# Four reorderings in the adaLN block's gather loop: gap products ahead of undo products, side products one tile earlier, evictions ahead of weighting, and row scaling in two bursts

## The chip, the cores and the metric

The kernel runs on one NeuronCore of one Trainium2 chip. It is one program with an instruction stream for each engine: TensorE (PE), VectorE (DVE), ScalarE (ACT), GpSimd (POOL) and SyncE (SP, which issues most of the DMAs). The engines meet only through semaphores, and each of them issues its instructions in the order in which they are written. The metric is the device time in microseconds (us); the figure quoted is the median of three runs.

## The reference

The input x is 16 sequences of 512 tokens with 128 channels. Both halves of the block are modulated by a condition vector.

```python
mod = silu(c) @ wmod                      # six vectors of 128 for each sequence
h = layernorm(x) * (1 + ca) + sa
x = x + ga * gather_conv(h)               # the first half
h = layernorm(x) * (1 + cb) + sb
x = x + gb * top2_of_8_experts(h)         # the second half
```

`gather_conv` computes for each token and each of 8 heads a period and a phase from `h @ wave_w.T`, takes 32 positions from them (`pos = token + phase + freq * taps`, clipped), reads the 16 channels of the head there with linear interpolation, and adds them up with weights. The weights are read from 64 bins per head (`h @ kernel_w.T`) by the distance of the tap. The result goes through `out_w`. The second half scores 8 experts for each token, takes the two best, and adds their gated two-layer outputs.

## The kernel before

The sequences are worked on in 8 pairs (`PAIRS`), with the 1024 tokens of a pair spread over 128 partitions and 8 "rounds" (`RES`, index r). A round has 8 heads (index h), and one head of one round is a tile T: 512 tiles in all, 64 for each pair. No gather is executed. Instead, the number of taps that lie below each grid point is made by matrix products, and the interpolation becomes a product with differences.

The path of a tile T through the engines is this. The number in brackets is the line in the kernel before.

- TensorE `gap_on(T)` [1004]: a 32-row by 512 product into one of four PSUM banks. It waits for `s_aw`, that is for `weighted(T-4)`, which frees the bank.
- ScalarE `gap(T)` [792]: a Relu in place in PSUM.
- TensorE `tile_on(T)` [1009] waits for that and adds a product; `undone_on(T)` [1013] adds another and closes the bank.
- VectorE `weighted(T)` [1325]: clamp and multiply with the bin weights into `aw`, in one instruction or two.
- TensorE `turn_tile(T)` [1019]: four transposes of `aw` into one of two PSUM banks (`ps_t`).
- The eviction to `att`: ScalarE `tile_evicted(T)` [800] for even h, VectorE `tile_evicted(T)` [1335] for odd h.
- TensorE `weigh` [1040]: the products with the differences of h, four heads at a time; `weigh_edges` [1050] and `turn_edges` [1026] treat the ends.

TensorE's loop works on two tiles at a time. For even h it issues what is called "the group" below: `tile_on` and `undone_on` of tiles T+2 and T+3, and `gap_on` of tiles T+4 and T+5. Then come `turn_tile(T)` and `turn_tile(T+1)`, and between and behind these the other work of that h. Tile T uses 32-row strip T modulo 4 of the array.

The units of `ps_t` are taken in turn from a fixed list (`unit_order`). A unit waits until the unit two places before it has been evicted.

A second PSUM bank (`side`) is used by one product at a time: the bins of a round [965] at h = 3, and once a pair or twice the waves [958], expert scores [1072], ranks [1081] and output products [1062]. VectorE reads the bank for each, and the next product waits for that read.

ScalarE also scales the layer-norm rows for POOL (`centred` [753], four 128-by-128 rows for each half of a pair): rows `hx` for the next pair in rounds 1 and 2, rows `hrow` of the pair before in rounds 2 and 3. POOL then modulates them (`first_norm`, `second_norm`).

After the loop (at about 945 us of the span) come the last expert choice, the expert layers over 135 slot tiles, and the sum of the two expert outputs. The change doesn't touch them.

Of the kernel before, what the change touches and what calls it, by code (L numbers as in the profile page):

```python
# [4 lines left out]
B, L, C = 16, 512, 128  # L5
HEADS, D, TAPS, BINS = 8, 16, 32, 64
P = 128
RES = 8
# [100 lines left out]
def build(nc, x, wave_wT, wave_b, kern_wT, kern_b, out_wT, w12T, w3T, gateT, cT, wmod,  # L109
          c_n, c_p, c_e, c_tok, c_ident, c_iota, c_tri, c_id, c_trash, c_tile, out):  # L110
    fp32, bf16, i32, u32 = mybir.dt.float32, mybir.dt.bfloat16, mybir.dt.int32, mybir.dt.uint32
    ALU, ACT, AX = mybir.AluOpType, mybir.ActivationFunctionType, mybir.AxisListType
# [5 lines left out]
    def by_head(ap):  # L118

        return ap.rearrange("p (d h) -> p h d", h=HEADS)  # L120
# [12 lines left out]
    with ctx:  # L133
# [378 lines left out]
        def _(pool):  # L512
# [35 lines left out]

            def first_norm(i, half):

                pool.wait_ge(s_c1, RES * (i - 1) + RES // 2 * (half + 1))
                pool.wait_ge(s_m1, 32 * i)
                last = modulated(hx, mb1[:, 1, :], mb1[:, 0, :], half)
                if half:
                    last.then_inc(s_h, 1)

            def second_norm(i, half):

                pool.wait_ge(s_c2, RES * i + RES // 2 * (half + 1))
                last = modulated(hrow[:, 0, :, 0:C], mb[:, 4, :], mb[:, 3, :], half)  # L560
                if half:
                    last.then_inc(s_gc, 1)
# [141 lines left out]
            i = PAIRS - 1  # L704
# [23 lines left out]
        def _(act):  # L728
# [9 lines left out]
                act.wait_ge(s_at, UNIT["ht", i, n] + 1)  # L738
                act.activation(ht[:, i % 2, 4 * n:4 * n + 4, :].rearrange("p r t -> p (r t)"), ps_t[UNIT["ht", i, n] % 2][:, :], ACT.Copy).then_inc(s_ev, 1)

            def centred(which, i, r):
                if r == 0:
                    act.wait_ge(s_in2 if which else s_in1, i + 1)
                    if which and i:
                        act.wait_ge(s_scat, 16 * TOP * RES * i)
                    elif which:
                        act.wait_ge(s_spare, 16 * SPARE)
                    else:
                        act.wait_ge(s_at, UNIT["ht", i - 1, 1] + 1)
                        act.wait_ge(s_hst, 32 * i)  # L750
                src = xo[:, r, :] if which else xc[:, i % 3, r * C:r * C + C].rearrange("p (h d) -> p h d", d=D)
                dst = hrow[:, 0, r, 0:C] if which else by_head(hx[:, r, :])
                act.activation(dst, src, ACT.Identity, bias=shift[:, which, r:r + 1], scale=rstd[:, which, r:r + 1]).then_inc(s_c2 if which else s_c1, 1)

            def waves(i):
                act.wait_ge(s_wv, i + 1)
# [70 lines left out]
            for T in range(NT):  # L827
                i, R, r, h = T // TILES, T // HEADS, T // HEADS % RES, T % HEADS
                last, more = i - 1, i + 1 < PAIRS
                if T + BANKS < NT:  # L830
                    gap(T + BANKS)
                if h % 2 == 0:
                    tile_evicted(T)
                if h == 1 and R + 1 < NR:
                    counted(R + 1)
                if h == 3:
                    edge_evicted(R, 0)
                if h == 3 and R:
                    copied(R - 1)
                if h == 5:  # L840
                    edge_evicted(R, 1)
                if i:
                    if 1 <= h + RES * (r - 2) <= RES:
                        centred(1, last, h + RES * (r - 2) - 1)
                    if r == 3 and h >= 6:
                        h2_turned(last, h - 6)
                    if (r, h) == (4, 5):
                        gap_tanh(last)
                if more:
                    if 1 <= h + RES * (r - 1) <= RES:  # L850
                        centred(0, i + 1, h + RES * (r - 1) - 1)
                    if r == 2 and h >= 6:
                        h_turned(i + 1, h - 6)
                    if (r, h) == (3, 3):
                        waves(i + 1)
                    if r == 4 and h >= 6:
                        params_turned(i + 1, h - 6)
                    if r == 5 and h >= 6:
                        params_turned(i + 1, h - 4)
                    if r == 6 and h >= 6:  # L860
                        steps_turned(i + 1, h - 6)
# [34 lines left out]
        def _(pe):  # L896
# [114 lines left out]
            def undone_on(T):  # L1011
                at, params = strip(T)
                nc.tensor.matmul(ps_s[T % BANKS][:, :], params, cn[at, 1, :], start=False, stop=True, skip_group_check=True).then_inc(s_n, 1)  # L1013
# [87 lines left out]
            for T in range(NT):  # L1101
                i, R, r, h = T // TILES, T // HEADS, T // HEADS % RES, T % HEADS
                last, more = i - 1, i + 1 < PAIRS
                if h % 2 == 0 and T + 2 < NT:
                    tile_on(T + 2)
                    tile_on(T + 3)
                    undone_on(T + 2)
                    undone_on(T + 3)
                    if T + BANKS < NT:
                        gap_on(T + BANKS)  # L1110
                        gap_on(T + BANKS + 1)
                turn_tile(T)
                if h == 1 and R:
                    weigh(R - 1, 1)
                if h == 1 and R + 1 < NR:
                    counts(R + 1)
                if h == 3 and R + 2 < NR:
                    bins(R + 2)
                if h == 3:
                    turn_edges(R, 0)  # L1120
                if h == 5:
                    weigh(R, 0)
                    turn_edges(R, 1)
                if h == 7:
                    weigh_edges(R, 0)
                    weigh_edges(R, 1)
                if i:
                    if (r, h) == (0, 7):
                        outputs(last, 1)
                    if r == 3 and h >= 6:  # L1130
                        h2_turned(last, h - 6)
                    if (r, h) == (4, 1):
                        scores(last)
                    if (r, h) == (5, 1):
                        ranks(last)
                if more:
                    if r == 2 and h >= 6:
                        h_turned(i + 1, h - 6)
                    if (r, h) == (3, 1):
                        waves(i + 1)  # L1140
                    if r == 4 and h >= 6:
                        params_turned(i + 1, h - 6)
                    if r == 5 and h >= 6:
                        params_turned(i + 1, h - 4)
                    if r == 6 and h >= 6:
                        steps_turned(i + 1, h - 6)
                if (r, h) == (6, 1):
                    outputs(i, 0)
            weigh(NR - 1, 1)
            outputs(PAIRS - 1, 1)  # L1150
# [53 lines left out]
        def _(dve):  # L1204
# [182 lines left out]
            for T in range(NT):  # L1387
                i, R, r, h = T // TILES, T // HEADS, T // HEADS % RES, T % HEADS
                last, more = i - 1, i + 1 < PAIRS
                if T + 2 < NT:  # L1390
                    weighted(T + 2)
                if h % 2:
                    tile_evicted(T)
                if h == 2 and R + 1 < NR:
                    edge_terms(R + 1)
                if h == 5 and R + 2 < NR:
# [196 lines left out]
```

## Time and profile before

| | us |
|---|---|
| median of three runs | 1313.72 |
| lowest, highest | 1312.75, 1317.72 |
| the profiled execution | 1317.72 |
| its span | 1315.8 |

| engine | busy us | share of the span |
|---|---|---|
| TensorE matmul | 1102.9 | 84% |
| VectorE | 844.3 | 64% |
| ScalarE | 801.1 | 61% |
| GpSimd | 592.7 | 45% |

Matmuls are pipelined and their ends are modelled, so a busy TensorE isn't one at its peak. The share over the span mixes the loop with the expert stage behind it. What an edit of the loop is worth is read from stretches within the loop.

In a timeline row stand the start, the duration of the merged instructions, the engine, the line and operation, what is written and read, and how many instructions are merged; the bracket gives the idle time before them and what ended it.

### The profile page before, as it was taken

To read this page: it belongs to the slowest core of one execution; us is meant where nothing else is said; L and a number is where in the kernel's file an instruction comes from. 1 tells how busy PE (TensorE), PEld (TensorE's weight loads), DVE (VectorE), ACT (ScalarE), POOL (GpSimd) and SP (SyncE) were. 2 spreads that over 40 slices of the span, in tenths; PEclk is the share of its full clock that TensorE was granted. 3 is DMA by queue.
4 is the path that set the end of the run, shared out by engine and by line. 5 is a ranking of instruction groups with operands and counts; after the bars stand their busy time and mean duration, and the time that the engine had idled before them with its cause. 6 is when DMAs were issued, how large, how long until landed. Compare 5 with 4: busy or idle time off the path is not lost.

```text
span 1315.8 us, 34896 instructions
## 1 busy us (share of the span) xinstructions
PE 1102.9 (84%) x11855; PEld 725.3 (55%) x11855; DVE 844.3 (64%) x2508; ACT 801.1 (61%) x1650; POOL 592.7 (45%) x838
## 2 busy tenths in 40 slices
PE   4799998998899899889989988999814999998930
PEld 2466665666666656656656665665512565565520
DVE  4477877686787778678777867787651333333336
ACT  2477785677678668767866776786501555555520
POOL 4233154356337435634743662442536455455420
PEclk9899999999999999999999999999956999999975
DMA  5646465456546545644654554554512532222247
GB/s 173 169 126 177 114 177 144 127 145 180 138 124 186 147 125 158 177 128 122 197 146 121 162 147 128 140 155 112 183 38 76 159 110 72 70 72 72 66 152 252
DMA packets 213179, 179.82 MB, mean 137 GB/s; under 512 B 147600, under 2 KB 183184, under 8 KB 212368
## 3 DMA queue, kind: packets, MB, share of 16 engines
q1 hardware_dynamic: 204336, 159.68, 44.5%
q0 software_dynamic: 8672, 17.92, 4.1%
q8 instruction: 101, 1.65, 0.5%
q14 instruction: 70, 0.57, 0.2%
HBM read 95.42 MB, written 82.12 MB: 135 GB/s over the span
## 4 chain that ended last, share of the span: by engine, by line
PE 66%; DVE 9%; issue 8%; POOL 7%; ACT 4%; DMA 4%; SPq 1%; DVEq 0%; POOLq 0%; ACTq 0%
PE ps L1019 14%; PE ps L1040 8%; PE ps L1166 8%; PE ps L1009 6%; PE ps L1026 5%; PE ps L965 4%; PE ps L1181 4%; PE ps L1013 3%; DVE aw L1325 2%; PE ps L1062 2%; PE ps L1050 2%; PE ps L1173 2%; ACT att L800 2%; DMA att<-y_scratch 2%; PE ps L1160 1%
## 5 line engine op out<-in xcount | busy, mean ns | idle before, releaser
L1325 DVE SCALAR_TENSOR_TENSOR aw<-ps,ks 128x64 f32<-128x64 f32 (+7 forms) x960 | 366.5, 433 | 210.2 <-PE ps L1013 172.4
L792 ACT ACTIVATE ps<-ps,f 128x512 f32<-128x512 f32 x512 | 342.6, 670 | 75.0 <-PE ps L1004 74.5
L1019 PE MATMUL ps<-ident,aw 128*128 128x128 f32 x2048 | 288.2, 281 | 23.0 <-ACT att L800 16.3
L1019 PEld LDWEIGHTS ps<-ident,aw 128*128 128x128 f32 x2048 | 220.5, 141 | 136.3 <-issue 116.9
L623 POOL COPY kn<-kn 128x256 f32<-128x256 f32 x64 | 25.4, 398 | 393.1 <-DVE kn L1309 386.8
L724 POOL DMA_INDIRECT y_scratch<-aw,idu x135 | 129.4, 958 | 128.9 <-ACT aw L884 127.7
L1335 DVE COPY att<-ps 128x512 f32<-128x512 f32 x256 | 174.1, 680 | 17.3 <-PE ps L1019 16.1
L800 ACT ACTIVATE att<-ps 128x512 f32<-128x512 f32 x256 | 152.3, 595 | 11.0 <-PE ps L1019 10.6
L807 ACT ACTIVATE att<-ps 128x512 f32<-128x512 f32 x128 | 76.5, 598 | 116.3 <-PE ps L1026 115.9
L592 POOL DMA_INDIRECT slot_scratch<-hrow,spotu x128 | 127.8, 998 | 38.8 <-issue 33.0
L871 ACT ACTIVATE ee<-ps 128x256 f32<-128x256 f32 x135 | 51.9, 384 | 152.6 <-PE ps L1166 152.6
L1485 DVE TENSOR_TENSOR aw<-ee,ps 128x256 f32<-128x256 f32 x135 | 56.8, 421 | 136.8 <-ACT ee L871 136.8
L1166 PE MATMUL ps<-kn,ee 128*128 x270 | 142.9, 611 | 0.1
L1040 PE MATMUL ps<-att,dl 128*32 128x128 f32 x4096 | 139.2, 277 | 0.3 <-DVE att L1335 0.3
L1009 PE MATMUL ps<-cn,ptt 32*128 32x512 bf16 x512 | 113.6, 390 | 5.4 <-ACT ps L792 5.4
L1040 PEld LDWEIGHTS ps<-att,dl 128*32 128x32 f32 x4096 | 104.6, 110 | 22.1 <-issue 21.6
L1004 PE MATMUL ps<-cp,ptt 32*128 32x512 bf16 x512 | 107.2, 391 | 3.8 <-DVE aw L1325 3.6
L1013 PE MATMUL ps<-cn,ptt 32*128 32x512 bf16 x512 | 107.1, 380 | 0.0
L965 PE MATMUL ps<-kw,ht 128*128 128x512 f32 x128 | 74.9, 669 | 29.5 <-DVE wv L1293 10.9
L1026 PEld LDWEIGHTS ps<-ident,ka 128*128 128x128 f32 x512 | 59.7, 145 | 64.7 <-issue 43.6
L1026 PE MATMUL ps<-ident,ka 128*128 128x128 f32 x512 | 84.1, 288 | 12.1 <-POOL ka L636 11.1
L1160 PE MATMUL ps<-ident,dl 128*128 128x128 f32 x135 | 38.3, 283 | 54.7 <-DMA dl<-slot_scratch 32.5
(177 smaller groups left out, 1652.5 us busy)
## 6 DMA issues: line engine op xcount, KB each, us to landing
k_scratch<-kn SPq DMA_DIRECT2D x64, 512.0 KB, 3.7
ka<-e_scratch SPq DMA_DIRECT2D x64, 512.0 KB, 3.5
ks<-k_scratch SPq DMA_DIRECT2D x128, 130.0 KB
e_scratch<-kr SPq DMA_DIRECT2D x128, 126.0 KB, 3.4
dl<-slot_scratch SPq DMA_DIRECT2D x135, 65.0 KB, 1.8
att<-y_scratch SPq DMA_DIRECT2D x16, 512.0 KB, 5.2
xc<-in_x SPq DMA_DIRECT2D x8, 512.0 KB, 6.6
h_scratch<-hx SPq DMA_DIRECT2D x16, 256.0 KB, 4.4
```

The lines of the kernel that those rows point to most:

```text
L592: pool.indirect_dma_start(out=slots[:, :], out_offset=bass.IndirectOffsetOnAxis(ap=spotu[:, k * RES + r:k * RES + r + 1], axis=0), in_=hro ...
L724: pool.indirect_dma_start(out=yscr[:, :], out_offset=bass.IndirectOffsetOnAxis(ap=idu[:, s:s + 1], axis=0), in_=yrow[:, y, :], in_offset=N ...
L792: act.activation(ps_s[T % BANKS][:, :], ps_s[T % BANKS][:, :], ACT.Relu, scale=f27[:, i % 2, r, h:h + 1]).then_inc(s_e, 1)
L800: act.activation(att[:, h, :], ps_t[UNIT["tile", T] % 2][:, :], ACT.Copy).then_inc(s_ev, 1)
L1009: nc.tensor.matmul(ps_s[T % BANKS][:, :], params, cn[at, 0, :], start=False, stop=False, skip_group_check=True)
L1013: nc.tensor.matmul(ps_s[T % BANKS][:, :], params, cn[at, 1, :], start=False, stop=True, skip_group_check=True).then_inc(s_n, 1)
L1019: last = nc.tensor.transpose(bank[:, j * P:j * P + P], aw[:, T % RING, j * P:j * P + P], ident[:, :])
L1026: last = nc.tensor.transpose(bank[:, k * P:k * P + P], ka[:, R % 2, QUAD * g + k, :], ident[:, :])
L1040: last = nc.tensor.matmul(ps_y[ROWS * k:ROWS * k + ROWS, g * P:g * P + P], dl[:, R // RES % 2, j, h, :], att[:, h, j * P:j * P + P], start ...
L1166: nc.tensor.matmul(ps_h[j % 2][:, :], xT[:, j % 2, :], w12[:, bass.ds(experts[j % 8] * (2 * FF), 2 * FF)], start=True, stop=True).then_inc ...
L1325: ins = nc.vector.scalar_tensor_tensor(dst[:, a:b, :], src[:, a:b, :], -TAPS * SCALE, rows(ks[:, R % 2, h, o:o + 1], [[0, b - a], [1, HP]] ...
L1335: nc.vector.tensor_copy(att[:, h, :], ps_t[UNIT["tile", T] % 2][:, :]).then_inc(s_dv, 1)
```

## The change

Nothing is computed in another way, and no instruction is added or removed. Four orders and some semaphore counts differ:

1. ScalarE's `centred` scales four rows at once, at h = 1 and h = 3 of rounds 1 (for `hx`) and 2 (for `hrow`), instead of one row at each of eight successive heads. The semaphores `s_c1` and `s_c2` count halves instead of rows, and GpSimd's waits are adapted.
2. TensorE's group has `gap_on` of T+4 and T+5 ahead of `undone_on` of T+2 and T+3.
3. TensorE's outputs, scores, ranks and waves come one head earlier: behind the first `turn_tile` of two instead of behind the second.
4. VectorE evicts tile T (odd h) ahead of weighting tile T+2.

```diff
 def first_norm(i, half):
-                pool.wait_ge(s_c1, RES * (i - 1) + RES // 2 * (half + 1))
+                pool.wait_ge(s_c1, 2 * i - 1 + half)
...
 def second_norm(i, half):
-                pool.wait_ge(s_c2, RES * i + RES // 2 * (half + 1))
+                pool.wait_ge(s_c2, 2 * i + half + 1)
...
-            def centred(which, i, r):
-                if r == 0:
+            def centred(which, i, half):
+                if half == 0:
...
-                act.activation(dst, src, ACT.Identity, bias=shift[:, which, r:r + 1], scale=rstd[:, which, r:r + 1]).then_inc(s_c2 if which else s_c1, 1)
+                for r in range(4 * half, 4 * half + 4):
...
+                    last = act.activation(dst, src, ACT.Identity, bias=shift[:, which, r:r + 1], scale=rstd[:, which, r:r + 1])
+                last.then_inc(s_c2 if which else s_c1, 1)
...
-                    if 1 <= h + RES * (r - 2) <= RES:
-                        centred(1, last, h + RES * (r - 2) - 1)
+                    if (r, h) in ((2, 1), (2, 3)):
+                        centred(1, last, h // 2)
...
-                    if 1 <= h + RES * (r - 1) <= RES:
-                        centred(0, i + 1, h + RES * (r - 1) - 1)
+                    if (r, h) in ((1, 1), (1, 3)):
+                        centred(0, i + 1, h // 2)
...
                     tile_on(T + 2)
                     tile_on(T + 3)
-                    undone_on(T + 2)
-                    undone_on(T + 3)
                     if T + BANKS < NT:
                         gap_on(T + BANKS)
                         gap_on(T + BANKS + 1)
+                    undone_on(T + 2)
+                    undone_on(T + 3)
...
-                    if (r, h) == (0, 7):
+                    if (r, h) == (0, 6):
                         outputs(last, 1)
...
-                    if (r, h) == (4, 1):
+                    if (r, h) == (4, 0):
                         scores(last)
-                    if (r, h) == (5, 1):
+                    if (r, h) == (5, 0):
                         ranks(last)
...
-                    if (r, h) == (3, 1):
+                    if (r, h) == (3, 0):
                         waves(i + 1)
...
-                if (r, h) == (6, 1):
+                if (r, h) == (6, 0):
                     outputs(i, 0)
...
+                if h % 2:
+                    tile_evicted(T)
                 if T + 2 < NT:
                     weighted(T + 2)
-                if h % 2:
-                    tile_evicted(T)
```

VectorE in round 6 of a pair, from the eviction of head 1 (before). `aw` is what `weighted` writes, `att` the evicted tile, `kr` the edge terms, `xo` the read of the side bank:

```order
L1335 COPY att<-ps4 128x512
L1325 SCALAR_TENSOR_TENSOR aw<-ps0,ks 128x384
L1325 SCALAR_TENSOR_TENSOR aw<-ps0,ks 128x128
L1343 SCALAR_TENSOR_TENSOR kr<-en,kd 128x504
L1350 TENSOR_TENSOR xo<-ps7,xc 128x512
L1325 SCALAR_TENSOR_TENSOR aw<-ps1,ks 128x384
L1325 SCALAR_TENSOR_TENSOR aw<-ps1,ks 128x128
L1335 COPY att<-ps5 128x512
L1325 SCALAR_TENSOR_TENSOR aw<-ps2,ks 128x384
L1325 SCALAR_TENSOR_TENSOR aw<-ps2,ks 128x128
L1325 SCALAR_TENSOR_TENSOR aw<-ps3,ks 128x384
L1325 SCALAR_TENSOR_TENSOR aw<-ps3,ks 128x128
```

The same place in the changed kernel (its lines are two higher):

```order
L1337 COPY att<-ps4 128x512
L1327 SCALAR_TENSOR_TENSOR aw<-ps3,ks 128x384
L1327 SCALAR_TENSOR_TENSOR aw<-ps3,ks 128x128
L1327 SCALAR_TENSOR_TENSOR aw<-ps0,ks 128x384
L1327 SCALAR_TENSOR_TENSOR aw<-ps0,ks 128x128
L1345 SCALAR_TENSOR_TENSOR kr<-en,kd 128x504
L1352 TENSOR_TENSOR xo<-ps7,xc 128x512
L1337 COPY att<-ps5 128x512
L1327 SCALAR_TENSOR_TENSOR aw<-ps1,ks 128x384
L1327 SCALAR_TENSOR_TENSOR aw<-ps1,ks 128x128
L1327 SCALAR_TENSOR_TENSOR aw<-ps2,ks 128x384
L1327 SCALAR_TENSOR_TENSOR aw<-ps2,ks 128x128
```

The odd tiles (banks `ps1` and `ps3`) have moved behind an eviction; the even ones keep their place.

TensorE at the start of head 2 of round 5, before. `cn` with gap_ready is `tile_on`, the next row `undone_on`, `cp` is `gap_on`, `aw` the transposes:

```order
L1009 MATMUL ps<-cn,ptt 128x512 [waits gap_ready] x2
L1013 MATMUL ps<-cn,ptt 128x512 x2
L1004 MATMUL ps<-cp,ptt 128x512 [waits weighted] x2
L1019 MATMUL ps<-ident,aw 128x128 [waits tile_evicted_by_vector,weighted]
L1019 MATMUL ps<-ident,aw 128x128 x3
```

And in the changed kernel:

```order
L1011 MATMUL ps<-cn,ptt 128x512 [waits gap_ready] x2
L1006 MATMUL ps<-cp,ptt 128x512 [waits weighted] x2
L1015 MATMUL ps<-cn,ptt 128x512 x2
L1021 MATMUL ps<-ident,aw 128x128 [waits tile_evicted_by_vector,weighted]
L1021 MATMUL ps<-ident,aw 128x128 x3
```

The wait for the weighting now stands ahead of the undo products.

ScalarE from head 1 of round 1, before (`en` is the counts' read, `hx` a scaled row):

```order
L784 ACTIVATE en<-ps 128x504
L753 ACTIVATE hx<-xc,shift,rstd 128x8x16
L792 ACTIVATE ps<-ps,f 128x512
L800 ACTIVATE att<-ps 128x512
L753 ACTIVATE hx<-xc,shift,rstd 128x8x16
L792 ACTIVATE ps<-ps,f 128x512
```

And in the changed kernel:

```order
L786 ACTIVATE en<-ps 128x504
L754 ACTIVATE hx<-xc,shift,rstd 128x8x16 x4
L794 ACTIVATE ps<-ps,f 128x512
L802 ACTIVATE att<-ps 128x512
L794 ACTIVATE ps<-ps,f 128x512
```

Four rows now stand ahead of the Relu of head 6's tile instead of one.

## Rows read from the trace of the kernel before

**Rows 1.** The page's shares of the chain that ended last, by engine.
```profile
PE 66%; DVE 9%; issue 8%; POOL 7%; ACT 4%; DMA 4%; SPq 1%; DVEq 0%; POOLq 0%; ACTq 0%
```

**Rows 2.** Stretches: length, busy of PE, PEld, DVE, ACT, POOL; TensorE clock, DMA, GB/s.
```profile
200.00:900.00 700.00, 645.76 (x8131) 429.32 (x8132) 530.66 (x1517) 505.10 (x953) 341.99 (x506) 0.99 0.55 147
559.00:565.00 6.00, 5.06 (x29) 2.62 (x28) 3.74 (x16) 2.03 (x4) 1.77 (x3) 0.72 0.54 96
```

**Rows 3.** Groups by line, 200 to 900 us: busy, mean | idle before, releasers.
```profile
L1019 PE MATMUL ps<-ident,aw 128*128 128x128 f32 x1576 | 220.5, 280 | 19.1 <-ACT att L800 13.9 <-DVE att L1335 4.8 <-DVE aw L1325 0.4
L965 PE MATMUL ps<-kw,ht 128*128 128x512 f32 x99 | 57.4, 662 | 25.9 <-DVE wv L1293 9.7 <-DVE xo L1350 6.1 <-DVE cell L1357 6.0
L1026 PE MATMUL ps<-ident,ka 128*128 128x128 f32 x392 | 63.9, 287 | 4.5 <-POOL ka L636 4.4
```

**Rows 4.** Timeline, round 7 of the fifth pair, heads 0 to 6.
```profile
602.63 1.09 PE L1019 MATMUL ps<-ident,aw 128*128 128x128 f32 x8
...
605.52 1.10 PE L1019 MATMUL ps<-ident,aw 128*128 128x128 f32 x8
605.62 0.76 DVE L1325 SCALAR_TENSOR_TENSOR aw<-ps,ks 128x448 f32<-128x448 f32 x2 [0.88 <-PE ps L1013]
606.29 0.67 DVE L1343 SCALAR_TENSOR_TENSOR kr<-en,kd 128x504 f32<-128x504 int32 x1
606.89 0.75 DVE L1325 SCALAR_TENSOR_TENSOR aw<-ps,ks 128x448 f32<-128x448 f32 x2
607.55 0.68 DVE L1335 COPY att<-ps 128x512 f32<-128x512 f32 x1
608.38 1.09 PE L1019 MATMUL ps<-ident,aw 128*128 128x128 f32 x8
```

**Rows 5.** Timeline, the last transposes of round 6 and their eviction.
```profile
600.34 0.63 PE L1019 MATMUL ps<-ident,aw 128*128 128x128 f32 x4 [0.40 <-ACT att L800]
601.01 0.69 DVE L1335 COPY att<-ps 128x512 f32<-128x512 f32 x1 [0.58 <-PE ps L1019]
```

**Rows 6.** Timeline, transposes of heads 6 and 7 of round 7, and the next.
```profile
611.54 1.09 PE L1019 MATMUL ps<-ident,aw 128*128 128x128 f32 x8
614.02 1.09 PE L1019 MATMUL ps<-ident,aw 128*128 128x128 f32 x8
```

**Rows 7.** Timeline of the end of round 0, which has output products.
```profile
508.14 1.06 PE L1019 MATMUL ps<-ident,aw 128*128 128x128 f32 x8 [0.17 <-DVE att L1335]
509.73 2.02 PE L1062 MATMUL ps<-owg,yt 128*64 128x128 f32 x32
511.70 0.39 PE L1004 MATMUL ps<-cp,ptt 32*128 32x512 bf16 x2
511.91 0.38 PE L1013 MATMUL ps<-cn,ptt 32*128 32x512 bf16 x2
512.22 1.09 PE L1019 MATMUL ps<-ident,aw 128*128 128x128 f32 x8
512.39 0.66 ACT L792 ACTIVATE ps<-ps,f 128x512 f32<-128x512 f32 x1 [2.44 <-PE ps L1004]
```

**Rows 8.** Timeline of round 1 from head 2: ScalarE with scaled rows.
```profile
515.11 1.09 PE L1019 MATMUL ps<-ident,aw 128*128 128x128 f32 x8
515.17 0.61 ACT L753 ACTIVATE hx<-xc,shift,rstd 128x128 f32<-128x128 f32 x1
515.57 0.70 ACT L792 ACTIVATE ps<-ps,f 128x512 f32<-128x512 f32 x1
516.20 0.59 ACT L800 ACTIVATE att<-ps 128x512 f32<-128x512 f32 x1
516.67 0.62 ACT L753 ACTIVATE hx<-xc,shift,rstd 128x128 f32<-128x128 f32 x1
518.36 1.09 PE L1019 MATMUL ps<-ident,aw 128*128 128x128 f32 x8
```

**Rows 9.** Timeline: the wait for the side bank in round 6.
```profile
593.66 1.12 PE L965 MATMUL ps<-kw,ht 128*128 128x512 f32 x2 [1.01 <-DVE xo L1350]
```

More of the change, by code:

```diff
@@ L750, in centred @@
                         act.wait_ge(s_hst, 32 * i)
-                src = xo[:, r, :] if which else xc[:, i % 3, r * C:r * C + C].rearrange("p (h d) -> p h d", d=D)
-                dst = hrow[:, 0, r, 0:C] if which else by_head(hx[:, r, :])
-                act.activation(dst, src, ACT.Identity, bias=shift[:, which, r:r + 1], scale=rstd[:, which, r:r + 1]).then_inc(s_c2 if which else s_c1, 1)
+                for r in range(4 * half, 4 * half + 4):
+                    src = xo[:, r, :] if which else xc[:, i % 3, r * C:r * C + C].rearrange("p (h d) -> p h d", d=D)
+                    dst = hrow[:, 0, r, 0:C] if which else by_head(hx[:, r, :])
+                    last = act.activation(dst, src, ACT.Identity, bias=shift[:, which, r:r + 1], scale=rstd[:, which, r:r + 1])
+                last.then_inc(s_c2 if which else s_c1, 1)
             def waves(i):
```

## The prediction

> **What bounds the kernel now.** I read the page's chain first: two thirds of it are TensorE [rows 1]. The chain covers the whole span, so the next view is the busy time within the loop, over 700 us of it. TensorE is busy for 645.8 us of 700, VectorE for 530.7 and ScalarE for 505.1 [rows 2]. TensorE bounds the loop, and about 54 us in 700 are all that a better order could give it back. The groups by line say for what it waits: 25.9 us ahead of the bins product, which needs VectorE to read the side bank, 19.1 us ahead of the transposes, mostly for a bank that ScalarE or VectorE has yet to evict, and 4.5 us ahead of the edge transposes [rows 3].
>
> Then the timeline, which shows the beat. From one pair of transposes to the next it takes 2.89 us at head 0, 2.86 us at head 2 and 3.16 us at head 4 of round 7 [rows 4, 6], and 2.48 us at head 6 [rows 6]. The other engines have a lead in it. VectorE weights two tiles while TensorE transposes, and evicts only then: at head 2 it starts tile 4 0.10 us after the transposes, does the edge terms, tile 5, and the eviction at 607.55 [rows 4]. Tile 5 is finished at 607.64, 0.2 us ahead of the point where TensorE's next group (about 0.5 us ahead of 608.38) asks for it. So there is little lead to give away where the edge terms stand in the way.
>
> **Part 4, eviction ahead of weighting.** The odd tile's weighting now stands behind an eviction that can't start before the odd transposes are done. The chain from one start of transposes to the next becomes: the transposes 1.09 and 0.04 to the eviction (0.67 after the start of a single one of 0.63 [rows 5]); the eviction 0.60 until the next instruction starts (I take the edge terms' step, 606.29 to 606.89, since the durations are 0.68 and 0.67 [rows 4]); the weighting 0.75; 0.06 for the semaphore (an estimate: VectorE's and ScalarE's first instructions behind a product start 0.04 to 0.10 us after it [rows 4, 5]); then the gap product and, beside it, the undo product, 0.31 to the next transposes (511.91 to 512.22 [rows 7]). The sum is 2.85 us, a floor that wasn't there. Until now the same wait stood behind the undo products and VectorE was a tile ahead.
>
> Round by round, against what the trace shows now:
> - Head 0 to 2: 2.89 now, 2.85: nothing. In round 1 VectorE first adds the output products to x, one more step of 0.60: 0.10 + 0.67 + 0.60 = 1.37 until the eviction, so 3.09, or +0.20.
> - Head 2 to 4: the edge terms are in front, again 1.37, so 3.09 against 2.86: +0.23. In rounds 3 to 6 TensorE waits for the side bank there anyway (1.01 us in round 6 [rows 9]), which hides it; in rounds 1 and 2 the bursts below do. Rounds 0 and 7: 0.46.
> - Head 4 to 6: 3.16 covers 2.85.
> - Head 6 to 0: only the edge products (0.6) stand behind the last transposes. Round 7: 2.85 against 2.48, +0.37. Rounds 2 to 6 have another unit between and behind the transposes: from the last transposes 0.67 + 0.60 + 0.75 + 0.06 + 0.31 = 2.39 against 602.63 - 600.34 = 2.29 [rows 4, 5]: +0.10 each, 0.50. Round 1: nothing, since it waits for ScalarE today.
> - Where VectorE has statistics, periods or choices to do beside this (rounds 0, 3, 4, 7) the rows show no price. Below it is 0, where its idle time (0.88 [rows 4]) takes it, above 0.4 at each of four places. I take 0.15 each, 0.6, nearer to the idle time's answer.
>
> **Part 3, side products one tile earlier.** The wait ahead of the bins (25.9 us) doesn't move. VectorE's read stands behind the weighting of tile 4, which starts when the undo product of tile 4 ends, and both keep their place: 0.10 + 0.67 + 0.60 and the read come after the group wherever the product was. So part 3 gives nothing there. It costs cover. In round 0 the output products take 1.96 us (509.73 to about 511.69 [rows 7]) behind the last transposes. Moved between them, they leave only the edge products to cover the floor: 0.56 + 1.96 + 2.39 = 4.91 against 512.22 - 508.14 = 4.08 [rows 7], +0.83. In rounds 3 to 6 there are also weigh and count products behind the transposes: (0.56 + 2.39) = 2.95 against 2.89, +0.06 each, 0.24.
>
> **Part 2, gap products ahead of undo products.** In the rows the gap product already starts 0.21 us before the undo product that is queued ahead of it (511.70 and 511.91 [rows 7]); they use other strips of the array. Taken literally the edit gives nothing, and it puts the undo products behind the wait for the odd tile's weighting, which the 0.31 above contains. But ScalarE, idle for 2.44 us, starts on the gap product 0.30 us after its drawn end (512.09), close behind the undo product's end at 512.29 [rows 7], so the drawn start may be early. The Trainium skill (TensorE: Matmul & The Clock Gate, Step-by-step: what each phase is for) says that only weight loads are pulled ahead and matmuls stay in program order. By that rule the edit gives ScalarE its Relu 0.2 us earlier; the late start agrees with the rule, the drawn start doesn't. I take 0, as ScalarE isn't what TensorE waits for in most groups [rows 3]; the rival below takes the other.
>
> Parts 2 to 4 for a pair: 0.20 + 0.46 + 0.37 + 0.50 + 0.60 + 0.83 + 0.24 = 3.2 us, times 8 pairs, 26 us.
>
> **Part 1, bursts on ScalarE.** A scaled row takes 0.40 from its start to the next instruction's (515.17 to 515.57), a Relu 0.63, an eviction 0.47 [rows 8]. In round 1 today: row, Relu of tile 6, eviction, row, Relu of tile 7. With four rows first: 515.17 + 1.60 + 0.63 + 0.47 = 517.87 for the Relu of tile 7, which takes 0.70, then 0.06 and 0.52 from group to transposes (511.70 to 512.22 [rows 7]): 519.15 against 518.36, +0.8. The burst at head 3 delays in the same way the eviction of head 4, whose bank the second edge unit needs, and the next Relus: I take +0.9. In round 2 the first burst lies beside a wait for GpSimd's edge column (most of the 4.5 us of [rows 3], 0.7 a pair), and costs nothing; the second again +0.9. Against it stands the end of round 1, where the spread rows make TensorE wait for ScalarE (a part of the 13.9 us [rows 3]): -0.3. That is 2.3 us for each of 7 pairs, 16 us. Rows back to back aren't in the trace: the step can't be below 0.40 by much, and at most it is the duration, 0.61, which adds 0.63 to each burst and 13 us to the three that show.
>
> **The sum.** 26 + 16 = 42 us. The profiled execution took 1317.72 us (a span of 1315.8 and 1.9 around it), so it would be 1360; it is the slowest of the three runs, 4.0 above their median, so on the median's scale I predict 1355. The loop alone changes; the 370 us behind it stay.
>
> **Rivals.**
> - *Slower by the clock too.* In the stretch at 559 us the granted clock was 0.72 of full [rows 2]. It lies between the two levels, 1.2 and 2.4 GHz, so about 3.4 of the 6 us were at the lower level, a loss of 1.7 us. Just before it, TensorE did small score products and waited for the side bank. If each of the 21 burst waits brings such a dip, that is 36 us more: 1391. Against it: rounds 1 and 2 have dense work around the waits, and the 1.01 us wait of [rows 9] had no such effect. Chance 0.10.
> - *No change.* The new waits take the place of old ones: TensorE has 54 us of waiting in 700 already, and VectorE's and ScalarE's idle time (24% and 28% of the loop) could absorb both delays. It needs the floor of 2.85 to be 0.2 to 0.3 too high, so that only the round-0 case shows, and the bursts to drain. 1314, within 6. Chance 0.08.
> - *Faster.* The Relu comes 0.2 us earlier in all 255 groups, and VectorE's eviction 0.6 us earlier. What that can remove is TensorE's wait for those two engines ahead of the transposes, 13.9 + 4.8 us in 700 [rows 3], or 24 us over the 910 us of the loop: 1290. It decides if the odd weighting is never asked for before it is there, which needs more than 2.85 us in nearly every beat. The beats of 2.48 and 2.86 speak against it. Chance 0.07.
>
> **Chances and range.** 0.5% (6.6 us) is about what a measurement of this kernel tells from no change. My own case has 0.75: slower, by 2% to 5%. With the clock case slower has 0.85, no change 0.08, faster 0.07. The low end takes half of 26 us and a third of 16, less some 10 us of the faster case's gain: 1322. The high end takes the longer step (13), the hidden burst shown (6), 0.4 at each VectorE place (8) and a third of the clock's dips (12): 1394. The range leaves the faster case out, and most of no change.
>
> **What would show it.** On the beat: 2.85 to 2.9 us between transposes at head 6 of round 7, with the gap product (its new line two higher) waiting for the weighting; the group's own idle time ahead of gap products up from near nothing to some 10 to 20 us in the loop. On the round-0 end: 4.9 instead of 4.1 us. On the bins: the idle time still near 26 us in 700. On ScalarE: four rows in a row at 0.40 and TensorE's `tile_on` or edge transposes waiting behind them in round 1. VectorE's wait for the undo products should grow. The prediction is wrong if the beat at head 6 stays near 2.5, or if the bins' wait falls by more than a half, for then part 3 works by a path that I don't see.

## The result and the profile after

The changed kernel takes 1356.08 us (median of four, 1352.61 to 1356.72) against 1313.68 us in the same comparison. The ratio is 1.0311, with a 95% interval of 1.0284 to 1.0339: slower by 3.1%, or 41 us (the two medians are 42.4 us apart). 1355 us was predicted. The profiled execution took 1353.92 us; the one before took 1317.72, so the two traces are only 36 us apart, and the rows below can show no more than that.

From the profile's page after, its span and busy times, and the same 700 us of the loop as in [rows 2]:

```profile
span 1351.8 us, 34896 instructions
PE 1113.7 (82%) x11855; PEld 732.3 (54%) x11855; DVE 853.9 (63%) x2508; ACT 797.2 (59%) x1650; POOL 589.0 (44%) x838
200.00:900.00 700.00, 630.36 (x7845) 418.42 (x7845) 516.67 (x1463) 480.17 (x912) 328.76 (x489) 0.99 0.53 142
```

TensorE is busy for 630.4 us instead of 645.8, with the same clock, and does 7845 matmuls instead of 8131: it waits more. For what, the groups by line say for the same stretch (busy, mean | idle before, releasers), to be held against [rows 3]:

```profile
L1021 PE MATMUL ps<-ident,aw 128*128 128x128 f32 x1508 | 218.4, 281 | 12.8 <-ACT att L802 12.8
L1006 PE MATMUL ps<-cp,ptt 32*128 32x512 bf16 x377 | 111.4, 387 | 18.6 <-DVE aw L1327 15.7 <-issue 0.8
L1028 PE MATMUL ps<-ident,ka 128*128 128x128 f32 x376 | 59.0, 279 | 19.6 <-ACT att L802 19.6
L967 PE MATMUL ps<-kw,ht 128*128 128x512 f32 x94 | 50.6, 620 | 18.7 <-DVE xo L1352 6.1 <-DVE cell L1359 4.9 <-DVE cell L1277 4.1
```

Two waits are new. The gap products (1006) are idle for 18.6 us, 15.7 of it for the weighting, where it was 1.2 us before. The edge transposes (1028) wait 19.6 us for ScalarE's eviction; before, they waited 4.5 us, nearly all for GpSimd. The transposes' wait for an eviction by VectorE (4.8 us) is gone, as the eviction now comes first. The bins' wait fell from 25.9 to 18.7.

**The first new wait**, in round 7 at head 6, the place of [rows 6]. TensorE and VectorE, with ScalarE's Relu:

```profile
511.43 1.09 PE L1021 MATMUL ps<-ident,aw 128*128 128x128 f32 x8
512.16 0.69 DVE L1327 SCALAR_TENSOR_TENSOR aw<-ps,ks 128x512 f32<-128x512 f32 x1
512.77 0.68 DVE L1337 COPY att<-ps 128x512 f32<-128x512 f32 x1
513.33 0.39 PE L1006 MATMUL ps<-cp,ptt 32*128 32x512 bf16 x1
513.37 0.68 DVE L1327 SCALAR_TENSOR_TENSOR aw<-ps,ks 128x512 f32<-128x512 f32 x1
513.75 0.66 ACT L794 ACTIVATE ps<-ps,f 128x512 f32<-128x512 f32 x1 [0.48 <-PE ps L1006]
514.11 0.39 PE L1006 MATMUL ps<-cp,ptt 32*128 32x512 bf16 x1 [0.39 <-DVE aw L1327]
514.11 0.39 PE L1015 MATMUL ps<-cn,ptt 32*128 32x512 bf16 x2
514.43 1.09 PE L1021 MATMUL ps<-ident,aw 128*128 128x128 f32 x8
```

The eviction (1337) starts behind the transposes. The odd tile's weighting starts 0.60 us after it and ends at 514.05. The second gap product starts at 514.11, 0.06 us later, with the undo products (1015) behind it, and the next transposes 0.32 us after that. From transposes to transposes it is 3.00 us, where [rows 6] has 2.48.

**The second new wait**, in round 1 at head 2, the place of [rows 8]:

```profile
531.90 1.76 ACT L754 ACTIVATE hx<-xc,shift,rstd 128x128 f32<-128x128 f32 x4
532.07 1.09 PE L1021 MATMUL ps<-ident,aw 128*128 128x128 f32 x8
533.45 0.69 ACT L794 ACTIVATE ps<-ps,f 128x512 f32<-128x512 f32 x1
534.08 0.58 ACT L802 ACTIVATE att<-ps 128x512 f32<-128x512 f32 x1
534.55 0.64 ACT L794 ACTIVATE ps<-ps,f 128x512 f32<-128x512 f32 x1
534.80 0.63 PE L1028 MATMUL ps<-ident,ka 128*128 128x128 f32 x4 [0.78 <-ACT att L802]
535.90 1.09 PE L1021 MATMUL ps<-ident,aw 128*128 128x128 f32 x8
```

Four rows take 1.55 us until the Relu starts, 0.39 each. TensorE waits 0.78 us for the eviction behind them, since the edge unit needs that bank. From transposes to transposes it is 3.83 us against 3.25 (515.11 to 518.36).

**The whole loop in beats.** The loop repeats for each pair, so the distances between the starts of TensorE's groups (the first `tile_on` row of each in the timeline) tell all of it. These are medians over the six middle pairs (the second to the seventh), in us; each row is a round, with the beats from head 0, 2, 4 and 6:

```
round   before                     after                      difference
0       3.22 2.86 3.16 4.33        3.73 2.86 3.49 4.58        +0.51  0.00 +0.33 +0.25
1       2.89 2.91 3.50 2.30        3.59 4.06 4.33 2.16        +0.70 +1.15 +0.83 -0.14
2       3.85 3.97 3.15 4.06        3.59 3.99 4.26 3.72        -0.26 +0.02 +1.11 -0.34
3       4.58 4.74 3.16 3.78        4.74 3.74 3.16 3.72        +0.16 -1.00  0.00 -0.06
4       4.58 4.75 3.17 3.86        5.41 4.12 3.40 4.15        +0.83 -0.63 +0.23 +0.29
5       4.04 3.80 3.16 3.52        4.09 3.80 3.16 3.46        +0.05  0.00  0.00 -0.06
6       4.84 4.13 3.16 3.77        5.36 4.13 3.16 3.72        +0.52  0.00  0.00 -0.05
7       2.89 2.86 3.16 2.16        3.00 2.86 3.39 2.16        +0.11  0.00 +0.23  0.00
sum     114.3                      119.1                      +4.8
```

A wait inside a group counts in the beat that this group begins, so the cost of round 7's head 6 stands in round 0. In round 4 the medians at heads 0 and 2 also hold dips of TensorE's clock, which come in some pairs only (see part 3 alone): 4.75 stands between 4.07 without a dip and 5.42 with one, and the 5.41 after stands between 4.88 and 5.94 to 6.38. Eight pairs of 4.8 are 38 us. The last group starts at 978.3 instead of 941.7 us of the span, 36.6 later, while the whole span grew by 36.0: the loss lies in the loop.

### The profile page after: what moved, and what is told of

Its sections match the earlier page's. It is cut to its first block and busy times, and to the rows that moved or that the text cites. A ratio compares the mean times of both kernels' runs of the same rounds, so it can differ in the third digit from the quotient of the medians.

```text
span 1351.8 us, 34896 instructions
## 1 busy us (share of the span) xinstructions
PE 1113.7 (82%) x11855; PEld 732.3 (54%) x11855; DVE 853.9 (63%) x2508; ACT 797.2 (59%) x1650; POOL 589.0 (44%) x838
## 5 line engine op out<-in xcount | busy, mean ns | idle before, releaser
L1327 DVE SCALAR_TENSOR_TENSOR aw<-ps,ks 128x64 f32<-128x64 f32 (+7 forms) x960 | 379.5, 434 | 137.8 <-PE ps L1015 99.8
L794 ACT ACTIVATE ps<-ps,f 128x512 f32<-128x512 f32 x512 | 338.3, 661 | 31.4 <-PE ps L1006 31.4
L1021 PE MATMUL ps<-ident,aw 128*128 128x128 f32 x2048 | 297.4, 283 | 15.3 <-ACT att L802 14.9
L1337 DVE COPY att<-ps 128x512 f32<-128x512 f32 x256 | 175.6, 686 | 116.5 <-PE ps L1021 115.3
L1006 PE MATMUL ps<-cp,ptt 32*128 32x512 bf16 x512 | 151.6, 390 | 30.7 <-DVE aw L1327 27.2
L1042 PE MATMUL ps<-att,dl 128*32 128x128 f32 x4096 | 142.6, 281 | 0.3 <-DVE att L1337 0.3
L1011 PE MATMUL ps<-cn,ptt 32*128 32x512 bf16 x512 | 106.6, 389 | 0.7 <-ACT ps L794 0.7
L1028 PE MATMUL ps<-ident,ka 128*128 128x128 f32 x512 | 80.7, 280 | 30.9 <-ACT att L802 28.3
L1015 PE MATMUL ps<-cn,ptt 32*128 32x512 bf16 x512 | 99.3, 383 | 0.0
L967 PE MATMUL ps<-kw,ht 128*128 128x512 f32 x128 | 71.3, 640 | 23.0 <-DVE xo L1352 7.1
L786 ACT ACTIVATE en<-ps 128x504 int32<-128x504 f32 x64 | 37.8, 591 | 87.6 <-PE ps L994 87.4
```

What stands on the lines that cost most here:

```text
L794: act.activation(ps_s[T % BANKS][:, :], ps_s[T % BANKS][:, :], ACT.Relu, scale=f27[:, i % 2, r, h:h + 1]).then_inc(s_e, 1)
L1006: nc.tensor.matmul(ps_s[T % BANKS][:, :], params, cp[at, :], start=True, stop=True).then_inc(s_p, 1)
L1011: nc.tensor.matmul(ps_s[T % BANKS][:, :], params, cn[at, 0, :], start=False, stop=False, skip_group_check=True)
L1021: last = nc.tensor.transpose(bank[:, j * P:j * P + P], aw[:, T % RING, j * P:j * P + P], ident[:, :])
L1028: last = nc.tensor.transpose(bank[:, k * P:k * P + P], ka[:, R % 2, QUAD * g + k, :], ident[:, :])
L1042: last = nc.tensor.matmul(ps_y[ROWS * k:ROWS * k + ROWS, g * P:g * P + P], dl[:, R // RES % 2, j, h, :], att[:, h, j * P:j * P + P], start ...
```

## Experiments

Each kernel is the kernel before with one or more of the four parts, or another edit. Ratios are to the kernel before on the same chip; "us" behind one is the ratio less one, times 1313.7.

**Part 1 alone** (the bursts, as in the diff of the change).

> The kernel before with part 1 alone: four rows scaled in a burst. Theory A (two costs of like size, the floor from evicting first and the bursts): +14 to +20 us, with TensorE's edge transposes waiting for ScalarE's eviction some 20 us in 700. Rival B (nearly all of the loss is the bursts): +30 us or more. Rival C (the bursts drain, and the loss is the eviction order's): within 5 us of before.

Ratio 1.0046 (1.0028 to 1.0064): +6.0 us, outside all three, between theory A and rival C. What TensorE waits for, from 200 to 900 us (total, times, longest):

```profile
PE ps L1028 <- ACT att L802: 23.1, 22, 1.3
PE ps L1021 <- ACT att L802: 14.2, 30, 0.6
PE ps L967 <- DVE xo L1352: 6.1, 6, 1.0
...
PE ps L967 <- DVE wv L1295: 3.7, 6, 0.6
```

The wait that A named is there with its 20 us. What failed is the other side of A's account, what the bursts give back. The beats that differ from before are +1.15 and +0.83 in round 1, +0.03 and +1.11 in round 2 at heads 2 and 4, and on the other side -0.13, -0.65 and -0.28 at round 1 head 6, round 2 head 0 and head 6, and -1.01 in round 3 at head 2. Together that is +1.05 a pair, 7 us over seven pairs. (Round 4 head 2 is also longer in this trace, +0.67 in the median, since the clock dips there in all six middle pairs and not in three.) The -1.01 in round 3 isn't ScalarE's. Before, VectorE's edge terms take 1.68 us there, in the shadow of a GpSimd operation:

```profile
543.28 2.08 POOL L615 TENSOR_TENSOR dt<-ht 128x896 f32<-128x896 f32 x1
543.54 0.75 DVE L1325 SCALAR_TENSOR_TENSOR aw<-ps,ks 128x192 f32<-128x192 f32 x2 [2.57 <-PE ps L1013]
544.21 1.68 DVE L1343 SCALAR_TENSOR_TENSOR kr<-en,kd 128x504 f32<-128x504 int32 x1
545.82 0.28 DVE L1293 TENSOR_TENSOR wv<-ps,wbias 128x128 f32<-128x128 f32 x1
546.15 1.13 PE L965 MATMUL ps<-kw,ht 128*128 128x512 f32 x2 [1.62 <-DVE wv L1293]
```

With the bursts GpSimd has done it before VectorE comes there:

```profile
545.94 2.08 POOL L615 TENSOR_TENSOR dt<-ht 128x896 f32<-128x896 f32 x1
...
549.86 0.67 DVE L1345 SCALAR_TENSOR_TENSOR kr<-en,kd 128x504 f32<-128x504 int32 x1
550.45 0.28 DVE L1295 TENSOR_TENSOR wv<-ps,wbias 128x128 f32<-128x128 f32 x1
550.79 1.12 PE L967 MATMUL ps<-kw,ht 128*128 128x512 f32 x2 [0.61 <-DVE wv L1295]
```

The edge terms take 0.67 us, and TensorE waits 1.01 us less. The edge terms read both operands from SBUF. The Trainium skill (SBUF — State Buffer, Who interferes with whom) says that a VectorE instruction with two SBUF inputs contends with a GpSimd instruction that reads SBUF. The rows agree: 1.68 against 0.67 us, ending 0.53 us after the GpSimd operation (545.36), while the weighting at 543.54, which has one input in PSUM and runs beside the same GpSimd operation, keeps its 0.75.

**Part 2 alone** (gap products first).

> The kernel before with part 2 alone: gap products ahead of undo products. If the gap product was already done before the undo product, as its drawn start says: no change, or slower where the undo products now wait for the weighting (0 to +5 us). If products complete in the order in which they are issued: ScalarE's Relu starts about 0.1 to 0.2 us earlier against the transposes, some of the waits for ScalarE go, and the time falls by 3 to 10 us.

Ratio 1.0025 (1.0012 to 1.0039): +3.3 us. The second reading has its sign in the trace. Where ScalarE is idle and waits for the gap product, some 40 places in each trace, its Relu starts 0.42 to 0.44 us behind the product's drawn start, where before it was 0.66 to 0.70, and 0.10 us ahead of the transposes, where it was 0.14 to 0.17 behind them. The beats are about 0.05 us shorter at head 6 of rounds 3, 5 and 6 and at head 0 of round 0. But the gain of 3 to 10 us didn't come: the median is 3.3 us up. That profiled execution, 1312.85 us, was the fastest of its 13 runs (median 1319.54). The trace doesn't show where the others lose, and the granted clock was 0.952 in it and 0.931 to 0.947 in the others. It is left open.

**Part 3 alone** (side products one head earlier).

> The kernel before with part 3 alone: side products one head earlier. Theory A: no change within 4 us, since VectorE's read of the side bank keeps its place behind the weighting of tile 4, so the wait ahead of the bins product stays near 25 us in 700; its cost of cover shows only together with evicting first. Rival: the bins wait falls and 10 us or more are gained.

Ratio 0.9952 (0.9935 to 0.9968): -6.3 us, and that without the rival's cause. Its waits, same stretch:

```profile
PE ps L965 <- DVE wv L1293: 9.5, 6, 1.6
PE ps L965 <- DVE xo L1350: 6.1, 6, 1.0
PE ps L965 <- DVE cell L1357: 5.6, 7, 0.9
...
PE ps L965 <- DVE cell L1275: 4.1, 6, 0.7
```

25.3 us against 25.9: the bins' wait stays, as theory A has it, and the beats that change get longer (+0.16 at round 0 head 6, +0.14 at round 6 head 0, +0.05 at three others). What is left for the gain is the clock, as far as one trace of each kernel shows. Round 4 of the fifth pair in the kernel before, and with part 3 alone (the columns are those of [rows 2]):

```profile
555.00:567.00 12.00, 11.06 (x124) 7.79 (x124) 7.48 (x40) 6.64 (x13) 5.46 (x9) 0.86 0.55 124
```

```profile
555.00:567.00 12.00, 10.29 (x136) 6.65 (x138) 9.98 (x46) 7.66 (x15) 4.87 (x9) 1.00 0.53 123
```

In the kernel before, three of the six middle pairs have such a dip in round 4, with a beat of 5.42 us instead of 4.07, a fourth has one in round 3 (5.85 instead of 4.74), and the last pair one in round 4. With part 3 none of them is left. The products in the dip show the lower level, 1.2 GHz (before, round 4):

```profile
557.38 1.85 PE L1072 MATMUL ps<-gw,h2t 128*128 128x8 f32 x16
561.73 2.07 PE L965 MATMUL ps<-kw,ht 128*128 128x512 f32 x2 [0.94 <-DVE cell L1357]
563.60 1.06 PE L1026 MATMUL ps<-ident,ka 128*128 128x128 f32 x4
```

The bins product takes 2.07 us where it otherwise takes 1.12, the edge transposes 1.06 instead of 0.60.

**Only the scores early** (of part 3 the one line for `scores`).

> The kernel before with one product moved: the expert scores one head earlier. Part 3 as a whole gave 6.3 us, while none of its waits shrank, and its granted clock had no dip at the scores. Theory E (the gain is the clock: the score products, 16 small ones in 1.86 us right ahead of a group and the wait for the side bank, are parted by transposes): 1308 to 1313 us and no dip in round 4. Rival F (the gain comes from another of the moved products): as before, 1314 to 1319 us, with dips in round 4.

Ratio 0.9985 (0.9973 to 0.9996): -2.0 us, and the median, 1312.98, within E's range. But two dips are left in its trace, both in a round 3 (clock 0.72 at 540 and at 768 us), and none in the round 4 of a middle pair. So moving the scores removes the dip there, but gives only a third of part 3's gain. The rest should lie with the waves, ranks or outputs, of which no run moved one alone.

**Part 4 alone** (evict first).

> The kernel before with part 4 alone: VectorE evicts before it weights. Theory A: the floor of 2.85 to 3.0 us from transposes to transposes, without the round-0 term (0.8 us a pair, which needs part 3): +15 to +20 us. Rival B (all of the loss is the bursts): within 5 us of before. Rival D (the floor needs part 2, which puts the undo products behind the wait): +5 us at most here.

Ratio 1.0143 (1.0121 to 1.0165): +18.8 us, as theory A says. Rivals B and D fall. The beats carry the floor: +0.51 in round 0 at head 0, +0.33 there at head 4, +0.23 in round 7 at head 4, +0.11 at the start of rounds 3 and 7, +0.18 and +0.22 in round 4 at heads 0 and 4, and +0.36 at the start of round 6. Without the dips, the beats of a pair grow by about 2.2 us, 18 us over eight pairs.

**Parts 2 and 4.**

> Parts 2 and 4 together. Part 4 alone cost 18.8 us and part 2 alone 3.3. Theory A (the undo products now stand behind the wait for the late weighting, but the transposes stood there already): the two add up, 1334 to 1342 us, and the beats between groups equal those of part 4 alone within 0.1 us. Rival D (the gap product's new place makes the floor): 1350 us or more.

Ratio 1.0201 (1.0184 to 1.0218): +26.4 us. The median, 1341.23, is in theory A's range, but the beats aren't those of part 4 alone within 0.1: at round 1 head 6 it is 2.61 instead of 2.44, and at round 4 head 6 4.15 instead of 3.88. So where the weighting is late, standing in front of the undo products costs 0.2 to 0.3 us more. Over a pair this is only 0.36 us, or 3 us of the 7.6 that part 2 adds; the other 5 aren't explained.

**Parts 3 and 4.**

> Parts 3 and 4 together. Alone they gave -6.3 and +18.8 us. Theory A: the output products, moved from behind the last transposes of round 0, no longer cover the floor, so 0.8 us a pair comes on top of the sum of the two, 1332 to 1338 us, and the two beats around the end of round 0 are together 0.8 to 0.9 us longer than with part 4 alone. Rival: they only add, 1326 to 1330 us.

Ratio 1.0204 (1.0187 to 1.0221): +26.8 us, 14 more than the sum of the two, and 1343.0 is above both ranges. The mechanism is there: the two beats around the end of round 0 are 4.58 + 3.58 us against 4.42 + 2.89 with part 4 alone, +0.85 a pair. What the range missed is that part 3's gain is lost in company: the dips are back, in three of the six middle pairs, now at head 0 of round 4 (5.77 to 6.11 us instead of 4.81). The changed kernel has them at the same place in three pairs. There the score products (1074) stand between two `turn_tile`, as in part 3 alone, and the lower level shows right behind them, in the weigh products (1042), with 1.94 us instead of 1.08. Rows of the changed kernel:

```profile
574.05 1.85 PE L1074 MATMUL ps<-gw,h2t 128*128 128x8 f32 x16
576.32 1.94 PE L1042 MATMUL ps<-att,dl 128*32 128x128 f32 x32
```

Why evicting first brings the dips back isn't shown.

**Parts 1 and 4.**

> Parts 1 and 4 together. Alone they cost 6.1 and 18.8 us. Theory A: what the burst gives back at the start of round 2 (0.64 us there in the run of part 1 alone) is caught by the floor of part 4, so about 0.4 us a pair comes on top: 1343 to 1348 us. Rival: they only add, 1341 us or less.

Ratio 1.0249 (1.0230 to 1.0269): +32.7 us, 8 more than the sum. The median, 1348.36, is 0.4 above A's range, and the gain at round 2 head 0 is 0.27 instead of 0.65 us, as A has it (the beat is 3.58 instead of 3.21). That is 0.38 us a pair, under 3 of the 8 us. The trace has dips in round 4 of four middle pairs, against two with part 4 alone; how much of the rest they are, one trace can't tell.

**Parts 1, 2 and 3, without evicting first.**

> Parts 1, 2 and 3, without evicting first. Alone they gave +6.1, +3.3 and -6.3 us. Theory A (only the eviction's place makes the others dear): they add, 1315 to 1323 us, and the beats of part 1 alone come back unchanged within 0.1 us, with the end of round 0 at 4.5 us instead of 4.33 and the next beat at 2.9. Rival (bursts or the moved gap products interact with the side products): 1328 us or more.

Ratio 1.0028 (1.0017 to 1.0039): +3.7 us, 1320.46 us, as theory A has it. The beats at the end of round 0 are 4.48 and 2.89, and those of the bursts +1.15, +0.83 and +1.12 as in part 1 alone. So without part 4 the change costs 4 us, and with it 41: the eviction's place brings 37 of them, though alone it costs 19.

**Another edit: VectorE reads the side bank first.** If part 3 can't shorten the bins' wait because VectorE's read keeps its place, then moving the read must.

```diff
+                if more and (r, h) == (3, 2):
+                    waves(i + 1)
+                if i and (r, h) == (4, 2):
+                    scores(last)
+                if i and (r, h) == (5, 2):
+                    ranks_read(last)
+                if (r, h) == (6, 2):
+                    new_x(i, 0)
                 if T + 2 < NT:
                     weighted(T + 2)
...
-                    if (r, h) == (3, 2):
-                        waves(i + 1)
```

(The other three calls are taken out of their old places in the same way.)

> The kernel before with one other edit: at head 2 of rounds 3 to 6 VectorE reads the side bank ahead of weighting tile 4, where it sits idle, instead of behind it and the edge terms. My reason why part 3 left TensorE's wait for the side bank alone was that this read stands behind the weighting. If so, the wait (25.9 us in 700) goes to under 5 us, the beats at head 2 of these rounds fall from 4.74, 4.07, 3.80 and 4.13 us to about 3.0 to 3.8, and the kernel takes 1285 to 1300 us. Rival: the bins product then waits for something else (the bank eviction of ScalarE or the edge column), 1308 us or more.

Ratio 0.9730 (0.9713 to 0.9748): 1281.39 us, 35 us faster than before and below the range expected. In its longest waits the bins product doesn't occur any more:

```profile
PE ps L1019 <- ACT att L800: 12.2, 25, 0.6
PE ps L1019 <- DVE att L1335: 7.2, 26, 0.3
PE ps L1026 <- POOL ka L636: 4.4, 5, 0.9
PE ps L1004 <- DVE aw L1325: 3.6, 14, 0.6
```

In round 4 of the fifth pair, VectorE reads the scores while TensorE does the group, and the bins product follows the transposes with no wait:

```profile
538.58 1.85 PE L1072 MATMUL ps<-gw,h2t 128*128 128x8 f32 x16
540.36 0.39 PE L1009 MATMUL ps<-cn,ptt 32*128 32x512 bf16 x2
540.47 0.23 DVE L1356 COPY sc<-ps 128x64 f32<-128x64 f32 x1 [2.03 <-PE ps L1072]
540.89 1.09 PE L1019 MATMUL ps<-ident,aw 128*128 128x128 f32 x8
541.41 0.76 DVE L1325 SCALAR_TENSOR_TENSOR aw<-ps,ks 128x256 f32<-128x256 f32 x2
```

The beats at head 2 of rounds 3 to 6 are 2.86 us each, from 4.74, 4.75, 3.80 and 4.13. Some comes back at head 4: 4.14 in round 3 and 3.54 in round 4, from 3.16. The sum of a pair is 109.4 us instead of 114.3.

**The early read with part 3.**

> The same early read together with part 3, so that the side product is already a tile back when VectorE comes to read it. Reason: part 3 took away the dips of the clock at the scores. If the read decides and the clock comes on top: 1280 to 1297 us, up to 5 us below the read alone. Rival: the dips came from the wait for the side bank itself, so the read alone removes them and part 3 adds nothing, or the 3 us that its longer beats cost.

Ratio 0.9753 (0.9734 to 0.9773): 1284.3 us, 3 us slower than the read alone. The rival holds: with the read alone no middle pair has a dip, and part 3 adds only its longer beats.

## Why the prediction was right, point by point

The time, the sign and the two new waits came out as predicted. But several terms of the 42 us were off, in both directions.

- **The floor** of 2.85 us. Measured 3.00 at round 7 head 6, +0.52 instead of +0.37; the reason is that VectorE's statistics had delayed the even tile's weighting to 0.73 us behind the transposes, so the eviction came at 1.34. The steps of it (0.60, 0.06, 0.31) came out as 0.60, 0.06 and 0.32. From head 2 to head 4: +0.23 in round 7, as worked out, and +0.33 in round 0. The ends of rounds 2 to 6 were to cost 0.10 each; with part 4 alone they cost 0.11, 0.18, nothing, 0.36 and 0.11. At round 5's end the chain is 2.39 us (478.71 to 481.10 with part 4 alone), as summed, but before it took 2.03 and not the 2.29 of round 6, from which I took all five: the parameter transposes behind the last tile take 0.40 us, and the `dt` ones of round 6 take 0.66. At round 4's end VectorE's expert choice makes TensorE wait already before (2.99 us), which hides the floor.
- **Head 0 with x added** was to give +0.20. With part 4 alone it is +0.14 (round 1, head 2); in the changed kernel the burst stands in the same beat, so it can't be told apart.
- **The output products moved** were to give +0.83. The two beats around the end of round 0 gave +0.25 and +0.70 in the changed kernel, which holds the 0.10 of part 4 too, and parts 3 and 4 against part 4 alone give +0.85.
- **VectorE's other work** was put at 0.6 a pair and came out near it in its places, round 0 head 4 (+0.10 above the floor's 0.23) and round 4 (+0.23 and +0.29). But the choice of 0.15 each was a guess, so that it fits is luck.
- **Part 3, no effect on the bins' wait** (25.3 of 25.9 us with part 3 alone): right. That it gives nothing was wrong for part 3 alone: there it gives 6.3 us, with fewer dips of the clock. I had the dip in my rows and used it only as a danger of the new waits. In the changed kernel the dips are back, so this error cost the sum nothing.
- **Part 2 at zero**: alone +3.3 us, with part 4 about 7.6, most of it unexplained. With no undo product in front, the gap product's drawn end (513.72) is followed by the Relu 0.03 us later, where it was 0.30 us [rows 7], so the drawn start of before was early. The Trainium skill (TensorE: Matmul & The Clock Gate, Step-by-step: what each phase is for) has matmuls stay in program order, and these rows agree. The Relu came 0.24 to 0.27 us earlier against the transposes, as the rival had it (0.2), and it gained nothing.
- **The bursts** at 16 us: alone they cost 6. The costs of the single bursts were near, 3.1 us a pair for the 2.6 of the sum (+1.15 and +0.83 for 0.8 and 0.9, the third hidden at +0.03, the fourth +1.11 for 0.9, 0.39 for the row). The way was another for the first: I had the group wait for the Relu, and it is the edge transposes that wait for the eviction ahead of it. What failed is the other side of the account: I gave 0.3 us back, and it is 0.65 + 0.13 + 0.28, and 1.01 us in round 3, where GpSimd's operation is now done before VectorE's edge terms start. In the changed kernel the 0.65 is 0.26, as the floor takes the rest.
- **The sum.** Parts 3 and 4 together measured 26.8 us, where their terms make 26. By difference (40.9 less 6.0) parts 2 to 4 are 35, 9 more. That books on them the 7.6 us of part 2 and also what the bursts and the floor do together, 8 us in the run of parts 1 and 4; parts 2, 3 and 4 without part 1 weren't run. By the beats of the changed kernel, round 1 head 2 to round 3 head 2, where the bursts act, hold +1.37 a pair, 10 us over seven pairs, and the rest +3.42, 27 us over eight. So the bursts' 16 us were too much by 6 to 10. That the total still meets the 41 us of the medians, and not the 36 of the two traces, is luck: costs that had no term in the sum, part 2 and what the parts do in company, fill the gap.
- **The expected signs.** The gap products' idle time, 10 to 20 us: 18.6 in 700. The end of round 0, 4.9 us: 523.99 to 528.95 in the changed kernel, 4.96. The bins near 26 us: 18.7, which missed, since the edge terms aren't held up any more (6 us of it, the wait for `wv` of 1.62 us each). VectorE's wait for the undo products was to grow, and it fell (its group was 210.2 us idle over the span, now 137.8), because the time it waits now is booked on the eviction (116.5 us). That sign was wrong.

The clock rival (0.10) fell: from the second pair to the end of the loop there are five dips before and four after (from 576 to 948 us), and none of the four stands in rounds 1 and 2, where the bursts are. The faster rival fell too: the eviction came earlier and removed the 4.8 us that it could, while the floor cost several times that.

## What to carry to other kernels

In a loop in which one engine bounds and the others run a tile ahead, an order edit costs nothing as long as the lead lasts, and then all of it at once; so work out each beat with its own cover, and don't carry one beat's cover to the next. Parts that are nearly harmless (+4 us for three of them together) can come to ten times that with a fourth which takes the lead away. When a wait doesn't move with its producer, look at the place of the reader in its own engine's queue: moving four reads ahead of an instruction for which VectorE only stood and waited gave 35 us.

## What the hardware showed that I had not expected

- TensorE's granted clock fell in round 4 of three in six pairs, in the kernel before, although TensorE waited there for under 1 us at a time. Just before stood 16 score products of 8 columns, a group with its transposes, and then the 0.94 us wait. Parting the score products from the group, or taking the wait away, each removed the dips in that round. But with VectorE evicting first they came back behind the parted products, so these two aren't the whole cause. One dip costs a beat of 5.42 instead of 4.07 us.
- With the undo products queued in front, ScalarE's waiting Relu started about 0.30 us after the gap product's drawn end, without them 0.03 to 0.05 us. So the drawn start of a matmul that uses other strips than the one in front can be early; here it was by about 0.25 us.
- VectorE's edge terms stretched from 0.67 to 1.68 us beside a GpSimd operation of 2.08 us, and the weighting beside it, whose two instructions have an input in PSUM, didn't (0.75 us for both).
- Four scaled rows in a burst on ScalarE take 0.39 us each, though a single one is drawn with 0.61.
